# A scaling multiplication moved from GpSimd to VectorE in the quantization of a fused attention and BitLinear kernel

**Profiler page.** The page is one execution under the profiler, slowest core; times in us unless marked ns, Lnnn a source line. Parts: engine busy times, 40 slices in busy tenths (PEclk is TensorE's granted clock), DMA queues, the critical chain, the costliest instruction groups (busy, mean ns, idle before and its releaser), DMA issues.

```text
span 4523.5 us, 52867 instructions; the slowest of 8 cores (4499.9 to 4523.5 us)
## 1 busy us (share of the span) xinstructions
PE 2499.7 (55%) x14308; PEld 1428.0 (32%) x14308; DVE 2276.3 (50%) x4767; ACT 1160.4 (26%) x1968; POOL 899.6 (20%) x1329
## 2 busy tenths in 40 slices
PE   3467777777777777345354444444535544445444
PEld 2233344444444444123222222222222222222221
DVE  2355555555555554245545555545554555555555
ACT  0111111111111111044333333332433332333341
POOL 1111100000000000023223322322322322232232
PEclk9788888888888888667677667677767767767777
DMA  6633222222222221500000000000000000000000
GB/s 102 150 101 101 94 67 65 62 62 62 63 72 78 71 70 38 164 18 1 24 24 10 15 24 24 1 24 24 1 24 24 10 15 24 24 1 24 24 1 33
DMA packets 174246, 204.90 MB, mean 45 GB/s; under 512 B 111456, under 2 KB 127872, under 8 KB 172928
## 3 DMA queue, kind: packets, MB, share of 16 engines
q1 hardware_dynamic: 144752, 117.61, 8.5%
q0 software_dynamic: 29200, 83.90, 7.3%
HBM read 159.52 MB, written 58.74 MB: 48 GB/s over the span
## 4 chain that ended last, share of the span: by engine, by line
DVE 36%; PE 24%; ACT 13%; issue 10%; DMA 10%; another core or an unknown queue 2%; DVEq 2%; POOL 2%; ACTq 1%; POOLq 0%; SPq 0%
PE pA L560 11%; ACT ca L786 6%; PE pB L498 5%; DVE mg L823 5%; DVE i32tr L895 5%; DVE ca L798 5%; DVE htr L780 4%; ACT hq_sb L900 4%; DVE hc_buf L892 4%; DMA wtmp<-w 3%; ACT hc_buf L819 2%; PE pA L916 2%; DVEq L90 2%; DMA kbt<-k 2%
## 5 line engine op out<-in xcount | busy, mean ns | idle before, releaser
L769 PE MATMUL pB<-yqTw,W1T 128*128 128x258 bf16 x2816 | 484.8, 332 | 693.2 <-DVE htr L780 685.2
L498 PE MATMUL pB<-xT_sb,KT 128*128 128x256 bf16 x4096 | 594.7, 295 | 51.2 <-ACT g_sb L507 50.2
L805 POOL TENSOR_TENSOR hc_buf<-ca 128x256 f32<-128x256 f32 x512 | 370.7, 724 | 1251.1 <-DVE ca L798 1219.2
L769 PEld LDWEIGHTS pB<-yqTw,W1T 128*128 128x128 bf16 x2816 | 306.2, 115 | 873.1 <-issue 788.4
L889 POOL TENSOR_TENSOR hc_buf<-hc_buf,S_sb 128x256 f32<-128x256 f32 x512 | 370.6, 724 | 715.4 <-DVE S_sb L872 641.9
L798 DVE SCALAR_TENSOR_TENSOR ca<-htr,cwb_sb,ca 128x256 f32<-128x256 f32 x512 | 248.0, 484 | 480.3 <-ACT ca L786 480.3
L560 PE MATMUL pA<-V_sb,g_sb 128*128 128x512 bf16 x2048 | 476.8, 398 | 0.0
L498 PEld LDWEIGHTS pB<-xT_sb,KT 128*128 128x128 bf16 x4096 | 393.8, 105 | 167.4 <-issue 67.7
L250 POOL DMA_DIRECT2D wtmp<-w x256 | 137.6, 538 | 1528.2 <-DVE wqb L315 1146.7
L900 ACT ACTIVATE hq_sb<-i32tr,m256c 128x512 bf16<-128x512 int32 x256 | 184.7, 722 | 979.3 <-DVE i32tr L895 971.3
L786 ACT ACTIVATE ca<-htr,cwb_sb 128x256 f32<-128x256 f32 x512 | 306.5, 599 | 412.9 <-DVE htr L780 408.6
(11 more groups left out here) (117 smaller groups left out, 2428.6 us busy)
## 6 DMA issues: line engine op xcount, KB each, us to landing
wtmp<-w POOLq DMA_DIRECT2D x256, 256.0 KB, 3.2
x_sb<-x SPq DMA_DIRECT2D x16, 1024.0 KB, 7.6
y_sc<-y_sb SPq DMA_DIRECT2D x16, 1024.0 KB, 5.1
y_win<-y_sc SPq DMA_DIRECT2D x32, 512.0 KB, 3.4
out<-y_win SPq DMA_DIRECT2D x32, 512.0 KB, 2.9
kbt<-k POOLq DMA_DIRECT2D x32, 256.0 KB, 4.1
V_sb<-v POOLq DMA_DIRECT2D x1, 8192.0 KB, 57.1
yqT_sc<-yqT_sb SPq DMA_DIRECT2D x32, 256.0 KB, 2.5
```

The lines of the kernel that those rows point to most:

```text
L498: O("tensor", lambda t, ss=ss, j=j, lo=lo, hi=hi: t.matmul(pB[:, lo:hi], KT[:, j * S + 128 * ss: j * S + 128 * (ss + 1)], xT_sb[:, j * TA: ...
L769: r = t.matmul(mp[:, lo:hi], W1T[:, j * H + 128 * hc: j * H + 128 * (hc + 1)], yqTw[wb][:, j * (TW + 2):(j + 1) * (TW + 2)], start=(j == 0 ...
L805: O("gpsimd", lambda g, hc=hc: g.tensor_tensor(hc_buf[:, hc * TW:(hc + 1) * TW], ca[hc % 2][:], ca3[hc % 2][:], ALU.add), W(c2_ok, c3_ok, ...
```

**Old kernel.**

| what | value |
|---|---|
| time, median of 2 runs | 4525.75 us (4522.07 to 4529.43) |
| the profiled execution: its time | 4525.07 us |
| its span on the slowest core | 4523.5 us |
| spans of the 8 cores | 4499.9 to 4523.5 us |
| granted TensorE clock, mean, as a share of full speed | 0.768 to 0.772 |
| busy: TensorE matmuls | 2499.7 us (55%) |
| busy: VectorE | 2276.3 us (50%) |
| busy: ScalarE | 1160.4 us (26%) |
| busy: GpSimd | 899.6 us (20%) |

**Reference program.**

```python
def act_quant(x):
    scale = 127.0 / jnp.clip(jnp.max(jnp.abs(x), axis=-1, keepdims=True), 1e-05)
    return jnp.clip(jnp.round(x * scale), -128, 127) / scale
...
h = bit_linear(x, w1)
h = depthwise_conv1d(h.transpose(0, 2, 1), conv_w, conv_b)
h = h.transpose(0, 2, 1)
h = jax.nn.silu(h)
return bit_linear(h, w2)
```

**Patch.** The multiplication of a chunk by `S2_sb` is issued on VectorE and counts on its semaphore. Operands, type, size and place are as before (128x256 float32, in place in `hc_buf`, 512 in all). The step behind it now waits for VectorE's own semaphore only. GpSimd keeps the addition at the end of a convolution chunk.

```diff
     def emit_quant_chunk(w, k, s2_ok, dbg_ok, hq_cnt, hc_last):
         sl = slice(k * TW, (k + 1) * TW)
         i2 = slice((k % 2) * TW, (k % 2) * TW + TW)
-        O("gpsimd", lambda g, sl=sl: g.tensor_tensor(
+        O("vector", lambda v, sl=sl: v.tensor_tensor(
             hc_buf[:, sl], hc_buf[:, sl], S2_sb[:], ALU.mult),
-            W(s2_ok, dbg_ok if k == 0 else None, sc.cur("gp")), "gp")
+            W(s2_ok, dbg_ok if k == 0 else None, sc.cur("ve")), "ve")
         O("vector", lambda v, sl=sl: v.tensor_scalar(
             hc_buf[:, sl], hc_buf[:, sl], MAGIC, MAGIC, ALU.add, ALU.subtract),
-            W(sc.cur("gp"), sc.cur("ve")), "ve")
+            W(sc.cur("ve")), "ve")
         O("vector", lambda v, sl=sl, i2=i2: v.tensor_scalar(
             i32tr[:, i2], hc_buf[:, sl], CQ, None, ALU.add),
             W(st["i32ac"][k % 2], sc.cur("ve")), "ve")
```

**Forecast.** VectorE's walk through the quantization was taken to set the end in the second phase. Octet gains of 2.35 us twice and 0.9 us, less 2.3 us, net 3.3 us per window, 50 us over 15, perhaps 2 more: 4476 us, range 4450 to 4515.

**Outcome.** The edit saved 0.63% of the run time.

The changed kernel is a little faster. It takes 0.9937 of the kernel before's time (95% interval 0.9912 to 0.9961), which is 29 us of 4525.75 us by the ratio and 18 to 40 us by the interval; this comparison leaves out executions in which one die ran disturbed. The medians of all runs are 4504.25 us (34 runs) and, for the kernel before, 4534.47 us (33 runs).

The account below looks back on a forecast made before the run.

Parts of the forecast that it names:

- the last window: Second phase, final window without convolution: gains perhaps another 2 us.
- GpSimd's multiplications slow VectorE's steps: Two VectorE steps behind the multiplication: 0.29 us each with GpSimd idle, 0.84 us for the first beside GpSimd's multiplications.
- the earlier start: Second and fourth octet: GpSimd's last addition lies on the path before; with its multiplication and slowed steps gone, 2.35 us less each.
- the third octet loses: Third octet, where GpSimd multiplied for free during SiLU and maximum: 9.2 us becomes 11.5 us, 2.3 us more.
- three terms: Per window: second and fourth octet 2.35 us less each, first 0.9 us less, third 2.3 us more; net 3.3 us less.
- VectorE's added work counts in full: Quantization, where VectorE sets the end: each added multiplication counts whole, about 0.53 us per chunk with the pause between instructions.
- The way to a slower result: New VectorE multiplication takes 0.76 instead of 0.43 us: 512 cost 169 us more, about 4645 us; slower by over 2%: 0.04.
- The rival: Multiplication with both operands in SBUF takes 0.76 us on VectorE, time about 4645 us; slower by over 2%: 0.04.

**Why the prediction was right in kind and too large in size.**

The forecast was a gain of 50 us, to 4476 us within 4450 to 4515 us. The ratio gives 4497 us, 29 us less than before, and the median of all runs is 4504 us: the direction and the range hold, and the gain came out at little more than half. (A window is 256 tokens; its 32 chunks of the hidden dimension are quantized in four groups of eight, here octets, each followed by the convolution of eight chunks of the next window. The GpSimd addition spoken of below ends a convolution chunk.)

**The main cause.** VectorE walks through the quantization and sets its length, so what counts is how long the multiplication holds up VectorE, and not which engine is less busy. On GpSimd the multiplication slowed VectorE's rounding steps beside it and could start only behind GpSimd's last addition; on VectorE it costs its own time. With the multiplication left out a window took 148.8 us. On GpSimd it cost, by the gaps before the convolution of the four octets, 3.7, 4.4, 0.1 and 4.4 us (13.03 - 9.30, 14.80 - 10.41, 22.16 - 22.06, 14.86 - 10.42), 12.7 us per window. On VectorE it costs 2.65 to 2.70 us in each, 10.7 us. The difference of 2.0 us, over 15 windows, is the 30 us that the traces show there; the last window adds 1.1 us, where the forecast had about 2 us.

**That GpSimd's multiplications slow VectorE's steps: right, and shown.** With the multiplication on VectorE and an idle one of the same size on GpSimd, whose result nothing in the quantization used, the first, second and fourth octet grew by 2.4, 2.6 and 2.6 us, 114 us over 15 windows. Beside it the rounding steps mostly took 0.52 and 0.65 us and the multiplication 0.78 us, instead of 0.29 and 0.42 us. The idle one even took less time on GpSimd than the real one, 0.62 against 0.72 us. The Trainium skill says in "SBUF — State Buffer", under "Who interferes with whom", that VectorE and GpSimd share a pair of ports which one instruction holds to its end. It counts tensor_scalar in the two-port modes, and tensor_tensor with two inputs in SBUF beside a GpSimd instruction that reads SBUF, among those that contend for them. The trace agrees for both kinds of VectorE instruction, by the times just given.

**That the earlier start counts: right, and more than half of the net gain hangs on it.** The forecast had GpSimd's last addition on the path before the change and off it after. GpSimd's multiplication stood in its queue behind that addition; VectorE's does not wait for that. With this wait put back, everything else as changed, the second and fourth octet grew by 0.7 us each, the 15 windows by 23 us of the 30 us gained, and the time was 0.999 of the kernel before (0.9963 to 1.0018). One wait is nearly as large as the net of two large terms.

**That the third octet loses: right, undersized.** There GpSimd had multiplied during the SiLU and the maximum. The forecast said 2.3 us more, and it measured 2.60 us. With this octet alone back on GpSimd its gap was as before the change (22.10 against 22.16 us) and the time was 0.9875 of the kernel before (0.9814 to 0.9936).

**The step that failed is the size of three terms, each about 0.3 us too favourable.** The forecast compared, per octet, the time from the end of VectorE's last step (in the first octet, from where GpSimd could start) to the next convolution, before and after the change, and its sum of 3.3 us less per window should have been 2.0 us.
- The second and fourth octet before the change were both read off one instance, 13.85 us. Its gap to the convolution was 15.10 us where the median window has 14.78 us, so 13.53 us was the typical value. Likewise 9.2 us for the third octet, where an undisturbed instance has 8.8 us. The two instances held pauses of 0.3 and 0.4 us in all, such as recur now and then in all these kernels; in the first, GpSimd's last addition began 0.28 us later than it mostly does.
- For every octet after the change 11.5 us was forecast. The third has 11.44 us in the median, but the second and fourth have 11.77 us: VectorE now starts while GpSimd's last addition runs, and its first rounding step takes 0.63 instead of 0.29 us beside it. The forecast took the interference away with the multiplications and forgot the addition.
- Together, by the gaps: the second and fourth octet gain 1.74 and 1.78 us where 2.35 us was forecast, the third loses 0.3 us more, and the first gains 1.08 us instead of 0.9 us. That makes 2.0 instead of 3.3 us per window, about 20 us over 15 windows.

**That VectorE's added work counts in full was wrong as a sentence, harmless in the sum.** Removing the multiplication from VectorE gave back 0.33 us per piece and not the 0.53 us that it takes with the pause behind it, since VectorE then waits 0.64 us per pair for the int32 buffer that ScalarE reads. The forecast had compared whole octets, read from the trace, and the octet with the multiplication on VectorE has no such wait.

**The way to a slower result did not occur.** The rival was a multiplication of 0.76 us, and a time of 4645 us. With both operands in SBUF it took 0.425 us in the mean, as the multiplication with one operand in PSUM (L780, 0.43 us) suggested. The 0.78 us did appear, but only beside GpSimd's work.

**What to carry to other kernels.**

Before moving an operation to another engine, ask stage by stage what it costs the engine that sets the pace: here the same eight multiplications cost 3.7 to 4.4 us per octet on GpSimd where they ran beside VectorE's rounding steps, 0.1 us where they ran under a long reduction, and 2.7 us on VectorE everywhere. So the best of the placements run was a mixed one, with only the third octet on GpSimd: 1.25% below the kernel before instead of 0.63%. The 95% intervals of the two overlap, but in the traces its 15 windows take 2357 against 2392 us. When the net is a difference of large terms, take each from the median of its instances and not from one, and list everything that still runs beside the new instruction.

**What the runs showed of the hardware.**

- VectorE's float32 tensor_tensor of 128x256 with both inputs in SBUF is slowed by a GpSimd tensor_tensor as its tensor_scalar steps are: 0.78 us instead of 0.42 us. The interference goes both ways, since GpSimd's addition took 0.84 instead of 0.72 us when VectorE's multiplication had started first. In a stream of both it was VectorE that gave way: in the kernel before, GpSimd's 512 multiplications kept to 0.72 to 0.77 us each, while VectorE's steps beside them went from 0.29 to 0.76 us. The maximum over 128x4096 was hardly touched, 7.05 against 7.00 us.
- Beside GpSimd the kernel before moved in step with it. VectorE's slow steps followed each other every 0.87 us in the fourth octet that the forecast used (0.76 us and the gap), and GpSimd did its eight multiplications in 6.79 us, one in 0.85 us.
- Pauses of about 0.3 us lie between instructions now and then on several engines, in every kernel run here, the one without a multiplication included. In the kernel before, for one, ScalarE's second scaled copy followed the first by 0.09 us in 508 of 512 cases and by 0.37 to 0.39 us in the other four. What the pauses are was not tried.
